# The experts' second product: six matmuls per block become five, with hi and lo of the last 64 rows of contraction in the two halves of the array

**Trace summary.** The page is one execution under the profiler, slowest core; times in us unless marked ns, Lnnn a source line. Parts: engine busy times, 40 slices in busy tenths (PEclk is TensorE's granted clock), DMA queues, the critical chain, the costliest instruction groups (busy, mean ns, idle before and its releaser), DMA issues.

```text
span 972.5 us, 21696 instructions
## 1 busy us (share of the span) xinstructions
PE 802.9 (83%) x6599; PEld 740.1 (76%) x6630; DVE 689.5 (71%) x2254; ACT 477.5 (49%) x1218; POOL 531.6 (55%) x514
## 2 busy tenths in 40 slices
PE   3453999999999999999999750899999999999800
PEld 3343788888888888888888650799999999999700
DVE  3451777998889988899887776566666666666434
ACT  2131555546455464554645433466666666666500
POOL 4421332655555555655555566377777777777700
PEclk9775999999999999999999865799999999999955
DMA  3697654654566545674441559588888888878698
GB/s 90 158 279 272 157 121 129 189 140 150 146 179 189 136 146 154 178 189 135 140 119 60 212 178 332 111 130 131 129 133 128 133 129 130 130 131 130 79 343 353
DMA packets 111803, 157.92 MB, mean 162 GB/s; under 512 B 12907, under 2 KB 94795, under 8 KB 111691
## 3 DMA queue, kind: packets, MB, share of 16 engines
q1 hardware_dynamic: 83803, 115.48, 40.5%
q0 software_dynamic: 26736, 36.85, 24.2%
q10 hardware_dynamic: 1152, 4.19, 1.1%
HBM read 74.52 MB, written 81.43 MB: 160 GB/s over the span
## 4 chain that ended last, share of the span: by engine, by line
PE 60%; DVE 13%; DMA 7%; SPq 6%; issue 5%; POOL 4%; ACT 4%; POOLq 0%; DVEq 0%; ACTq 0%
PE bank L547 38%; PE bank L587 4%; PE bank L631 4%; PE bank L765 3%; PE bank L784 3%; PE bank L615 3%; SPq L528 2%; DMA acc<-acc_scr 2%; PE bank L591 2%; DVE rope_b L1063 2%; DVE stats L1032 2%; ACT probs L871 2%; POOL roped L1412 2%; SPq L439 1%; PE bank L554 1%
## 5 line engine op out<-in xcount | busy, mean ns | idle before, releaser
L1472 POOL DMA_INDIRECT acc_scr<-yb,token x143 | 222.3, 1554 | 97.6 <-DMA acc_scr<-yb,token 54.2
L1439 POOL DMA_INDIRECT rows_scr<-xn,rows_of x128 | 135.6, 1059 | 56.7 <-issue 30.8
L547 PE MATMUL bank<-wexp,xbT_hi 128*128 x572 | 152.0, 348 | 0.0
L1077 DVE TENSOR_REDUCE row_max<-bank 128x2 f32<-128x512 f32 (+1 forms) x192 | 128.3, 680 | 32.5 <-PE bank L591 32.0
L871 ACT ACTIVATE probs<-bank 128x512 f32<-128x512 f32 x192 | 110.4, 604 | 47.7 <-PE bank L631 47.5
L547 PE MATMUL bank<-wexp,upT_hi 88*128 x572 | 120.1, 302 | 0.1
L631 PE MATMUL bank<-qst,kst 114*128 114x256 f32 (+1 forms) x512 | 94.6, 298 | 30.3 <-DMA qst<-nmax 18.6
L587 PE MATMUL bank<-kst,qst 112*128 112x256 f32 (+1 forms) x512 | 98.4, 298 | 20.1 <-DMA kst<-qk_scr 18.7
L1023 DVE TENSOR_TENSOR xbT_lo<-bank,xbT_hi 128x256 fp32r<-128x256 f32 x143 | 60.7, 424 | 64.5 <-ACT xbT_hi L978 64.5
L1419 POOL TENSOR_SCALAR_AFFINE_SELECT probs<-probs 128x1024 f32<-128x1024 f32 x64 | 70.7, 1105 | 57.9 <-ACT probs L871 56.8
L631 PEld LDWEIGHTS bank<-qst,kst 114*128 114x128 f32 x512 | 74.0, 197 | 33.3 <-DMA qst<-nmax 18.8
(11 more groups left out here) (195 smaller groups left out, 2268.3 us busy)
## 6 DMA issues: line engine op xcount, KB each, us to landing
xb<-rows_scr SPq DMA_DIRECT2D x143, 138.0 KB
qk_scr<-ropeds_hi SPq DMA_DIRECT2D x64, 256.0 KB, 2.5
qst<-qk_scr SPq DMA_DIRECT2D x64, 192.0 KB, 4.1
kst<-qk_scr SPq DMA_DIRECT2D x64, 192.0 KB, 3.8
acc<-acc_scr SPq DMA_DIRECT2D x24, 512.0 KB, 14.7
st<-in_wexp SPq DMA_DIRECT2D x16, 608.0 KB, 5.9
acc_scr<-zero SPq DMA_DIRECT2D x2, 4224.0 KB, 22.6
qk_scr<-ropeds_lo SPq DMA_DIRECT2D x32, 256.0 KB, 3.0
```

The source lines that it names most:

```text
L547: ins = e.matmul(region, stationary(s, k), moving(m, k), start=(j == 0), stop=(j == n - 1), skip_group_check=True)
L1077: e.tensor_reduce(row_max[:, half, h:h + n, i], view, AX.X, ALU.max).then_inc(s_max)
L1439: e.indirect_dma_start(rows_scr[:, :], bass.IndirectOffsetOnAxis(ap=rows_of[b % 2][:, i, r:r + 1].bitcast(U32), axis=0), x2[:, i, :], None ...
L1472: e.indirect_dma_start(acc_scr[j % NACC][:, :], bass.IndirectOffsetOnAxis(ap=token[j % NW][:].bitcast(U32), axis=0), yb[j % NYB][:], None, ...
```

**Old kernel.**

| | us |
|---|---|
| median of three runs | 973.97 (972.33 to 974.43) |
| profiled execution, its own time | 974.34 |
| its span in the trace | 972.5 |
| TensorE busy in the span | 802.9 (83%) |
| VectorE, ScalarE, GpSimd busy | 689.5, 477.5, 531.6 |
| mean granted share of TensorE's clock | 0.92 |

**Reference program.**

```
h = silu(einsum('td,eid->eti', xt, W1)) * einsum('td,eid->eti', xt, W3)   # 16 experts, i = 176
expert_out = einsum('eti,edi->etd', h, W2)                                # contraction over the 176
y = einsum('etd,te->td', expert_out, combine)                             # 4 experts per token
return (y + z).reshape(B, S, D)                                           # z: a shared expert
```

**Change tried.** W2's 176 rows of contraction are divided as 112 + 64 instead of 88 + 88. For the first 112 the three matmuls stay (hi·hi, hi·lo, lo·hi). For the last 64 rows, the stationary operand holds hi in partitions 0 to 63 and lo in 64 to 127, and the moving operand holds W2's rows twice. Then one matmul over 128 partitions with W2's hi gives hi·hi + lo·hi, and a second with W2's lo gives hi·lo, and lo·lo besides. That is five matmuls instead of six.

For this, `up` has its last 64 columns twice (a second, smaller multiplication on VectorE), both transposes are now of 128 columns, ScalarE copies 128 x 256 instead of 88 x 256, and VectorE makes lo in two instructions, of 112 x 128 and of 64 x 128 (in place in the upper half). `wexp` keeps its size.

```diff
-NC_E = I // IC
+IA, IB = 112, 64
...
-        up = [sb2(f"up{i}", [P, I], F32) for i in range(2)]
-        upT = [pair(f"upT{i}", [IC, NC_E, P], part2) for i in range(2)]
+        up = [sb2(f"up{i}", [P, I + IB], F32) for i in range(2)]
+
+        upT = [sb2(f"upT{i}", [P, 2, P], F32R) for i in range(2)]
+        upT_lo = [sb2(f"upT_lo{i}", [IA, P], F32R) for i in range(2)]
...
-                for c in range(NC_E):
-                    ins = e.transpose(ps[0:IC, c * P:(c + 1) * P], up[j % 2][:, c * IC:(c + 1) * IC], ident[:])
-                ins.then_inc(s_up_turned)
+                e.transpose(ps[:, 0:P], up[j % 2][:, 0:P], ident[:])
+                e.transpose(ps[:, P:2 * P], up[j % 2][:, IA:IA + 2 * IB], ident[:]).then_inc(s_up_turned)
...
-                product(ps[:, 0:D], lambda s, k: upT[j % 2][s][:, k, :],
-                        lambda m, k: weights(j, m, KT * SI + k * D, D, IC), NC_E).then_inc(s_y)
+                hi, lo = upT[j % 2], upT_lo[j % 2]
+                first = [weights(j, m, KT * SI, D, IA) for m in range(2)]
+                rest = [weights(j, m, KT * SI + D, D, P) for m in range(2)]
+                parts = ((hi[0:IA, 0, :], first[0]), (hi[0:IA, 0, :], first[1]), (lo[:], first[0]),
+                         (hi[:, 1, :], rest[0]), (hi[:, 1, :], rest[1]))
+                for n, (left, right) in enumerate(parts):
+                    ins = e.matmul(ps[:, 0:D], left, right, start=n == 0, stop=n == len(parts) - 1,
+                                   skip_group_check=True)
+                ins.then_inc(s_y)
...
-                e.activation(upT[j % 2][0][:],
-                             bank[(4, 5)[j % 2]][0:IC, 0:NC_E * P].rearrange("p (c t) -> p c t", c=NC_E), ACT.Copy
-                             ).then_inc(s_upT_hi)
+                e.activation(upT[j % 2][:], bank[(4, 5)[j % 2]][:, 0:2 * P].rearrange("p (c t) -> p c t", c=2),
+                             ACT.Copy).then_inc(s_upT_hi)
...
-                e.tensor_tensor(up[j % 2][:], silu[:], bank[(2, 3)[j % 2]][:, I:SI], ALU.mult).then_inc(s_up)
+                ps = bank[(2, 3)[j % 2]]
+                e.tensor_tensor(up[j % 2][:, 0:I], silu[:], ps[:, I:SI], ALU.mult)
+                e.tensor_tensor(up[j % 2][:, I:I + IB], silu[:, IA:I], ps[:, I + IA:SI], ALU.mult).then_inc(s_up)
...
-                lo_of([u[:] for u in upT[j % 2]],
-                      bank[(4, 5)[j % 2]][0:IC, 0:NC_E * P].rearrange("p (c t) -> p c t", c=NC_E)).then_inc(s_upT)
+                ps, hi = bank[(4, 5)[j % 2]], upT[j % 2]
+                lo_of((hi[0:IA, 0, :], upT_lo[j % 2][:]), ps[0:IA, 0:P])
+                lo_of((hi[IB:P, 1, :], hi[IB:P, 1, :]), ps[IB:P, P:2 * P]).then_inc(s_upT)
...
-    wexp[:, :IC, KT * SI:] = w2.reshape(E, NC_E, IC, D).transpose(0, 2, 1, 3).reshape(E, IC, NC_E * D)
+    wexp[:, :IA, KT * SI:KT * SI + D] = w2[:, :IA]
+    wexp[:, :IB, KT * SI + D:] = wexp[:, IB:, KT * SI + D:] = w2[:, IA:]
```

More of the change, by code:

```diff
@@ L41 @@
 NACC = 3
-WE = KT * SI + NC_E * D
+WE = KT * SI + 2 * D
 NEG = -1e30
```

**Outcome.** The kernel now needs 1.7% less time.

The changed kernel takes 956.42 us (median of four runs, 955.25 to 957.15), against 973.15 for the kernel before in the same comparison: ratio 0.9827, interval 0.9808 to 0.9845. It is faster by 16.7 us. The forecast was 959.0 with a range from 956.5; the time lies 0.08 us under that range. The profiled execution took 957.15 us with a span of 955.3, 17.2 less than the 972.5 of before.

The account below looks back on a forecast made before the run. TensorE was taken to bound the loop. Per block, -0.119 (matmul) + 0.008 (transposes) + 0.005 (rows) = -0.106 us, times 143 is -15.2 us, from the profiled 974.34 to a stated 959.0 us; range 956.5 to 964.5.

Parts of the forecast that it names:

- pieces of VectorE between the matmuls: Sign in the chain of the profile after that would make the prediction wrong; only matmul pieces were expected, step 2.01 to 2.02.
- Wider transposes: TensorE's two transposes of `up`, 128 instead of 88 stationary columns: 0.008 us more for the pair, 1.1 us in all.
- More rows of contraction: The five matmuls of the second product use 112 or 128 rows instead of 88: 0.005 us more a block, 0.7 us.
- rows and transposes free: Lower end of the range, 956.5 us: 974.3 - 17.0, and a little for the spread of runs.
- VectorE's price: Two more VectorE instructions a block: 0.22 to 0.38 us more, busy 1.63 to 1.79 us, under TensorE's 2.01.
- 0.08 us of overlap each: On VectorE, both added instructions overlap their neighbours by this much, so 377 ns of durations cost about 0.22 us.
- The cover: VectorE's 0.46 us wait behind the added work absorbs it; without cover, up to 0.377 us more a block, 54 us.
- The 0.47 us that the prediction left in front of `upT`: Time left between the lo instructions' end at 744.06 and TensorE's need of `upT` at 744.53.
- the wider forms cost TensorE more than charged: Rival, 12%: weight loads or rows on TensorE cost their upper bounds; 8.7 us gained, 965.6 us at worst.
- VectorE as the bound at 2.08 us: Rival, 4%: VectorE's durations count in full and set the step; gain only 6 us, 968 us.
- GpSimd as the bound: Rival, 4%: GpSimd's scatter sets the step at 2.12 us; nothing gained, 974 us.
- Slower by a wait for `upT_lo`: Rival, 4%: TensorE waits before the second product's first matmul; step 2.50 us, 54 us slower, 1028 us.

Follow-up runs that it names:

- experiment 1: Kernel before with the sixth matmul of the second product left out, all else as before: 957.02 us, ratio 0.9814.
- experiment 3: Changed kernel with a sixth matmul of 256 columns put ahead of the five, result the same: 973.67 us, ratio 0.9990.
- experiment 9: Changed kernel with two more 128 x 176 multiplications on VectorE in every block, results unread: 990.48 us, ratio 1.0174.
- experiment 2: Kernel before with both transposes of `up` 128 columns wide and the small multiplication that fills them: 973.97 us, ratio 0.9991.
- experiment 5: Kernel of experiment 2 with its six matmuls and copies over 128 partitions, the added ones meeting zeros in the weights: 973.87 us, ratio 0.9994.
- experiment 4: Changed kernel with lo in partitions 0 to 63 of the shared operand and hi in 64 to 127: 956.52 us, ratio 0.9818.
- experiment 6: Changed kernel with one more 128 x 176 multiplication on VectorE in every block, result unread: 956.43 us, ratio 0.9819.
- experiment 8: Kernel of experiment 4 with three matmuls in the second product, without the two with W2's lo: 941.98 us, one run.
- experiment 10: Kernel of experiment 4 (lo in the lower half) with the two added VectorE multiplications of experiment 9: 955.64 us, ratio 0.9811.

**Why the prediction was right and where it was wrong.**

**Direction, bound and mechanism were right.** TensorE sets the step before and after; the removed matmul is worth its distance between starts. The prediction took 0.119 us, experiment 1 shows 0.118, and 0.114 lies between experiment 3 and the changed kernel. But the evidence that the prediction named for the bound was weaker than it thought: a busy TensorE and a chain of matmuls alone appear in experiment 9 too, so its sign of being wrong, "pieces of VectorE between the matmuls", might not have come even if VectorE had set the step.

**The step that failed: the two charges on TensorE were mis-sized, and together had the wrong sign.** "Wider transposes" was charged with 0.008 us a block; experiment 2 shows 0.003. "More rows of contraction" was charged with 0.005; experiment 5 shows -0.0055. Between experiments 5 and 3 (two operands shared, another order of the weights, two lo instructions) another -0.0056 appears; which of these does it was not taken apart. Together the forms give 0.008 back, by experiment 3, where the prediction charged 0.013. With the matmul at 0.114, that is a step of 2.0016 instead of 2.017, 2.2 us over 143 blocks. The table under experiment 5 shows what the working left out: it priced the forms only at their own place, where they do cost 0.004, and put the rest of TensorE's list at nothing, where 0.008 came off (1191.6 to 1183.4 ns). The cause of that part stays open.

**The range failed by little.** Its lower end was "rows and transposes free". The bounds for both were written as "from nothing to", which excludes a gain without a reason: a difference between 0.222 and 0.225, read from two-decimal starts, has no sign. That the time fell outside by 0.08 us, and not just inside, was chance: the four runs spread over 1.9 us, and the medians of the four other kernels with the same TensorE list are 955.64 to 956.52. That the loop gave 17.4 us and not 15.2 was no chance. The starting point was sound: the kernel before was at 973.15 in the comparison, but at 973.8 to 974.3 beside the experiments.

**VectorE's price was too low, at no cost in time.** The prediction took 0.22 us (up to 0.38) and a busy time of 1.63 to 1.79 us a step; it is 212.67 / 242 x 2.0016 = 1.76, so 0.35 more than before. The assumption that failed is "0.08 us of overlap each": three instructions are held. The cover, though, was in the right place: the wait for `xbT_hi` took up the delay, and TensorE saw none of it, since its step is the same in experiment 4, where nothing is held. The 0.47 us that the prediction left in front of `upT` was no measure of the margin, however, because in a steady loop it is the sum of VectorE's distances that decides: experiment 6 fills the step with 0.25 more, experiment 9 overruns it.

**Rivals.** The first, the wider forms cost TensorE more than charged: the opposite happened. VectorE as the bound at 2.08 us: refuted, though the held instructions bring it nearer than the prediction thought. GpSimd as the bound: its limit is 1.86 us, as read from the earlier trace rows, and experiment 8 meets it in most steps; no two scatters start closer in the traces of before, after, 8 and 9. Slower by a wait for `upT_lo`: not in this kernel; experiment 9 shows the form that it takes.

**What to carry to other kernels.**

Where one engine's list has no gap, price an edit by the distance between starts in its list, and let small forms without a row of their own cost less than nothing as well as more, also at instructions that the edit leaves alone. A full busy share and a chain of one engine's pieces don't prove the bound: load or relieve the second engine, and see whether the step moves. Look at the work that is moved to the second engine as carefully as at what leaves the first: the gain here hangs on a VectorE margin of about 0.25 us a step, and which half of the partitions holds lo decides whether that margin is 0.25 or over 0.5. When an operand has to be put in halves, let what VectorE touches start at the same partition as its neighbours.

**What the runs showed of the hardware.**

- Three VectorE instructions whose operands changed from partition 0 to 64 or back cost 0.34 us more a step than the same instructions all starting at 0 (0.10, 0.12 to 0.13 and 0.11 us, from the distances of experiments 9 and 10).
- A float32 transpose of 88 or of 128 stationary columns costs the same on TensorE to within 0.002 us, 0.11 us between starts, although its weight load lasts 121 or 140 ns.
- Six matmuls of 256 columns over 128 rows instead of 88 leave their own part of the step as it is within 0.002 us (930.6 and 932.1 ns) and shorten the part behind it by 0.007; the whole step is 0.0055 shorter.
- TensorE can be shown as busy for 221.94 of 222 us at the full clock while it waits 0.2 us in every step for VectorE (experiment 9).
- An indirect scatter-add of 128 rows of 1 KB can start every 1.86 us on GpSimd, of which 1.55 us are shown as busy.
